# Two heads' query products in one slot, with the fifth product split over the two halves of the array

## The diff under test

Both heads' queries of a half are made in one slot: a_1 and b_1 in slot 0, a_0 and b_0 in slot 6; slots 1 and 7 have no filler any more. For each head the first four products stay as they are. The fifth, which took all 128 rows, now takes 64: head A's on the lower half of the array and head B's on the upper half, one right behind the other. Head B's weights for the upper half are kept in a new tile, st3, so each rounding of the second weight tile on ScalarE is split in two instructions of 64 rows. Where ScalarE copies the query jobs out of PSUM is not changed: b_1 in slot 1, b_0 in slot 7.

```diff
-    names += ["a_1"] * (u == 0) + ["b_1"] * (u == 1)
+    names += ["a_1", "b_1"] * (u == 0)
...
-    names += ["a_0"] * (u == 6 and nxt) + ["b_0"] * (u == 7 and nxt)
+    names += ["a_0", "b_0"] * (u == 6 and nxt)
...
-            def query(n, c, h, g):
-                if n == 0 and h == 0:
+            def queries(n, c, g):
+
+                if n == 0:
                     pe.wait_ge(c_hi_set, 2 * c + 2)
                     pe.wait_ge(dve_freed, free_at(None, f"cq{c}_1"))
-                if c == 0 and h == 0:
-                    pe.wait_ge(st_rot_hi, 2 * n + 2)
+                if c == 0:
+                    pe.wait_ge(st_rot_hi, 3 * n + 3)
                     pe.wait_ge(st_rot_lo, 2 * n + 2)
-                    pe.wait_ge(st_lat_hi, 2 * n + 2)
+                    pe.wait_ge(st_lat_hi, 3 * n + 3)
                     pe.wait_ge(st_lat_lo, n + 1)
                     pe.wait_ge(dve_freed, free_at(g, "m"))
-                o = open_job(g, f"{'ab'[h]}_{c}")
-                w, s = slice(h * P, (h + 1) * P), half(c)
-                pe.matmul(o, st1_hi[:, n % 2, w], c1_hi[:, s], start=True, stop=False)
-                pe.matmul(o, st1_hi[:, n % 2, w], c1_lo[:, s], start=False, stop=False)
-                pe.matmul(o, st1_lo[:, n % 2, w], c1_hi[:, s], start=False, stop=False)
-                pe.matmul(o, st2[:, n % 2, w], c2_hh[:, s], start=False, stop=False)
-                pe.matmul(o, st2[:, n % 2, w], c2_ll[:, s], start=False, stop=True).then_inc(job_done, 1)
+                s, outs = half(c), []
+                for h in range(2):
+                    w = slice(h * P, (h + 1) * P)
+                    o = open_job(g, f"{'ab'[h]}_{c}")
+                    pe.matmul(o, st1_hi[:, n % 2, w], c1_hi[:, s], start=True, stop=False)
+                    pe.matmul(o, st1_hi[:, n % 2, w], c1_lo[:, s], start=False, stop=False)
+                    pe.matmul(o, st1_lo[:, n % 2, w], c1_hi[:, s], start=False, stop=False)
+                    pe.matmul(o, st2[:, n % 2, w], c2_hh[:, s], start=False, stop=False)
+                    outs.append(o)
+                pe.matmul(outs[0], st2[0:R, n % 2, 0:P], c2_ll[0:R, s], start=False, stop=True).then_inc(job_done, 1)
+                pe.matmul(outs[1], st3[R:P, n % 2, P:2 * P], c2_ll[R:P, s], start=False, stop=True).then_inc(job_done, 1)
...
                 if u == 0:
-                    query(g, 1, 0, g)
-                if u == 1:
-                    query(g, 1, 1, g)
+                    queries(g, 1, g)
...
                 if u == 6 and nxt:
-                    query(g + 1, 0, 0, g)
-                if u == 7 and nxt:
-                    query(g + 1, 0, 1, g)
+                    queries(g + 1, 0, g)
...
-                for st, w in ((st1_hi, wr1), (st2, wr2)):
-                    act.activation(rot_cols(st, n), w, ACT.Copy).then_inc(st_rot_hi, 1)
+                act.activation(rot_cols(st1_hi, n), wr1, ACT.Copy).then_inc(st_rot_hi, 1)
+                act.activation(rot_cols(st2, n)[0:R, :], wr2[0:R, :], ACT.Copy).then_inc(st_rot_hi, 1)
+                act.activation(rot_cols(st3, n)[R:P, :], wr2[R:P, :], ACT.Copy).then_inc(st_rot_hi, 1)
 
             def latent_weights(n, g):
                 o = job(g, "m")
-                for x, st in enumerate((st1_hi, st2)):
-                    act.activation(lat_cols(st, n), o[:, x * P:(x + 1) * P].rearrange("p (a b) -> p a b", a=2),
+                for x, st, rows in ((0, st1_hi, slice(0, P)), (1, st2, slice(0, R)), (1, st3, slice(R, P))):
+                    act.activation(lat_cols(st, n)[rows, :, :], o[rows, x * P:(x + 1) * P].rearrange("p (a b) -> p a b", a=2),
                                    ACT.Copy).then_inc(st_lat_hi, 1)
...
-                pool.wait_ge(st_rot_hi, 2 * n + 2)
+                pool.wait_ge(st_rot_hi, 3 * n + 3)
                 pool.wait_ge(st_rot_lo, 2 * n + 1)
                 low = slice(R, P)
-                pool.tensor_tensor(rot_cols(st2, n)[low, :], wr2[low, :], rot_cols(st2, n)[low, :].bitcast(F32),
+                pool.tensor_tensor(rot_cols(st2, n)[low, :], wr2[low, :], rot_cols(st3, n)[low, :].bitcast(F32),
...
-                dve.wait_ge(st_lat_hi, 2 * n + 2)
+                dve.wait_ge(st_lat_hi, 3 * n + 3)
                 low = slice(R, P)
                 dve.tensor_tensor(lat_cols(st2, n)[low, :, :], o[low, P:2 * P].rearrange("p (a b) -> p a b", a=2),
-                                  lat_cols(st2, n)[low, :, :].bitcast(F32), ALU.subtract).then_inc(st_lat_lo, 1)
+                                  lat_cols(st3, n)[low, :, :].bitcast(F32), ALU.subtract).then_inc(st_lat_lo, 1)
```

More of the change, by code:

```diff
@@ L177, in build @@
         st2 = sb("st2", [P, 2, ST_W], F32R)
+        st3 = sb("st3", [P, 2, ST_W], F32R)
         y = sb("y", [P, T, D])
@@ L649, in _ @@
             key(0, None)
-            query(0, 0, 0, None)
-            query(0, 0, 1, None)
+            queries(0, 0, None)
             pe.wait_ge(ld_id, 3 * UNF)
@@ L919, in rotary_weights @@
             def rotary_weights(n):
-                pool.wait_ge(st_rot_hi, 2 * n + 1)
+                pool.wait_ge(st_rot_hi, 3 * n + 1)
                 pool.tensor_tensor(rot_cols(st1_lo, n), wr1, rot_cols(st1_hi, n).bitcast(F32), ALU.subtract
                                    ).then_inc(st_rot_lo, 1)
-                pool.wait_ge(st_rot_hi, 2 * n + 2)
+                pool.wait_ge(st_rot_hi, 3 * n + 3)
                 pool.wait_ge(st_rot_lo, 2 * n + 1)
                 low = slice(R, P)
-                pool.tensor_tensor(rot_cols(st2, n)[low, :], wr2[low, :], rot_cols(st2, n)[low, :].bitcast(F32),
+                pool.tensor_tensor(rot_cols(st2, n)[low, :], wr2[low, :], rot_cols(st3, n)[low, :].bitcast(F32),
                                    ALU.subtract).then_inc(st_rot_lo, 1)
```

## The program it belongs to

```python
c_q = hidden_states @ w_q_down                      # 1024 x 192
q_nope = (c_q @ w_q_up_nope)                        # 32 heads x 128
q_rope = _apply_rope(c_q @ w_q_up_rope)             # 32 heads x 64
c_kv = hidden_states @ w_kv_down                    # 1024 x 64
k_rope = _apply_rope(hidden_states @ w_k_rope)      # 1024 x 64
q_lat = jnp.einsum('bhsd,hdr->bhsr', q_nope, wuk)
scores = einsum(q_lat, c_kv) + einsum(q_rope, k_rope)
probs = softmax(where(causal, scores / sqrt(192), min))
out_lat = einsum(probs, c_kv)
out = einsum(out_lat, wuv)
return out @ w_out
```

## Where the time went without the edit

| | |
|---|---|
| median of three runs | 789.06 us (787.2 to 790.03) |
| the profiled execution's own time | 787.56 us |
| its span | 785.8 us |
| TensorE products busy | 751.3 us (96%), 4249 instructions |
| VectorE busy | 480.2 us (61%) |
| ScalarE busy | 449.6 us (57%) |
| GpSimd busy | 396.5 us (50%) |
| share of TensorE in the chain that ended last | 90% |
| granted TensorE clock, mean | 0.992 |

### One profiled run, no edit

How to read it: one execution, slowest core, us unless ns; L and a number is a source line. 1 busy time by engine, 2 the same in 40 slices (tenths; PEclk the granted TensorE clock), 3 DMA queues, 4 the chain that set the end, 5 groups by cost and what they waited for, 6 DMA issues and landing times.

```text
span 785.8 us, 12506 instructions
## 1 busy us (share of the span) xinstructions
PE 751.3 (96%) x4249; PEld 557.6 (71%) x4249; DVE 480.2 (61%) x1201; ACT 449.6 (57%) x1004; POOL 396.5 (50%) x336
## 2 busy tenths in 40 slices
PE   7869999999999999999999999999999999989696
PEld 3458686868777776868686878778686868675585
DVE  1556474757666565747475666656574757567765
ACT  2447566556566575655656665656565656554433
POOL 1244655646463636465564646363656546450361
PEclk9979999999999999999999999999999999999999
DMA  8323512020120203030201102020203010100002
GB/s 294 90 78 124 180 30 92 25 83 25 34 76 28 87 22 94 15 99 17 88 28 45 59 28 88 28 88 21 95 15 94 21 58 27 40 20 29 1 2 107
DMA packets 22592, 48.59 MB, mean 62 GB/s; under 512 B 4864, under 2 KB 5760, under 8 KB 22272
## 3 DMA queue, kind: packets, MB, share of 16 engines
q1 hardware_dynamic: 22528, 47.78, 19.4%
HBM read 35.83 MB, written 2.23 MB: 48 GB/s over the span
## 4 chain that ended last, share of the span: by engine, by line
PE 90%; DVE 5%; ACT 2%; DMA 1%; issue 1%; SPq 0%; POOL 0%; ACTq 0%; DVEq 0%
PE bank_ps L527 17%; PE bank_ps L518 16%; PE bank_ps L503 10%; PE bank_ps L507 9%; PE bank_ps L505 9%; PE bank_ps L550 4%; PE bank_ps L552 4%; PE bank_ps L551 4%; PE bank_ps L468 2%; PE bank_ps L536 2%; PE bank_ps L484 2%; PE bank_ps L486 2%; PE bank_ps L487 2%; PE bank_ps L485 2%; PE bank_ps L488 2%; PE bank_ps L641 1%
## 5 line engine op out<-in xcount | busy, mean ns | idle before, releaser
L1054 DVE CUSTOM_DVE_ANT_0 bank_ps<-bank_ps,maskrow 128x128 f32<-128x128 f32 (+7 forms) x256 | 195.8, 765 | 196.2 <-PE bank_ps L507 195.9
L805 ACT ACTIVATE probs_sb<-bank_ps,low_col 128x128 f32<-128x128 f32 (+7 forms) x256 | 190.0, 742 | 113.9 <-DVE low_col L1054 109.6
L794 ACT ACTIVATE turned<-bank_ps 128x512 f32<-128x512 f32 (+1 forms) x192 | 104.4, 544 | 147.1 <-PE bank_ps L518 145.0
L518 PE MATMUL bank_ps<-id,probs_sb 128*128 128x128 f32 x1152 | 169.2, 274 | 0.2 <-ACT probs_sb L805 0.2
L518 PEld LDWEIGHTS bank_ps<-id,probs_sb 128*128 128x128 f32 x1152 | 138.7, 141 | 14.2 <-ACT probs_sb L805 0.5
L527 PE MATMUL bank_ps<-turned,values 128*64 128x512 f32 (+3 forms) x768 | 141.1, 496 | 0.0
L954 POOL TENSOR_TENSOR q_lo<-raw,q_hi 128x512 fp32r<-128x512 f32 x62 | 79.8, 1287 | 116.1 <-ACT q_hi L768 113.9
L503 PE MATMUL bank_ps<-key_hi,q_hi 128*128 128x512 f32 (+5 forms) x384 | 118.5, 363 | 9.9 <-DMA key_lo<-key_lo 6.6
L503 PEld LDWEIGHTS bank_ps<-key_hi,q_hi 128*128 128x128 f32 x384 | 70.9, 190 | 61.0 <-ACT probs_sb L805 24.6
L507 PE MATMUL bank_ps<-key_hi,q_lo 128*128 128x512 f32 (+5 forms) x384 | 110.8, 343 | 0.0
L505 PE MATMUL bank_ps<-key_lo,q_hi 128*128 128x512 f32 (+5 forms) x384 | 110.7, 342 | 0.0
(11 more groups left out here) (153 smaller groups left out, 962.0 us busy)
## 6 DMA issues: line engine op xcount, KB each, us to landing
qw_sb<-in_qw SPq DMA_DIRECT2D x16, 576.0 KB, 5.5
ow_sb<-in_ow SPq DMA_DIRECT2D x16, 576.0 KB, 4.7
swp<-raw SPq DMA_DIRECT2D x128, 64.0 KB, 2.0
att<-inv_rows SPq DMA_DIRECT2D x64, 128.0 KB, 2.9
y<-in_x SPq DMA_DIRECT2D x1, 2048.0 KB, 9.2
out<-turned SPq DMA_DIRECT2D x8, 256.0 KB, 2.0
turned<-in_xT SPq DMA_DIRECT2D x4, 256.0 KB, 4.4
cos_sin<-in_tables SPq DMA_DIRECT2D x1, 1024.0 KB, 9.7
```

Source lines behind the costliest of these rows:

```text
L518: mm = pe.transpose(o[:, (j - 4 * c) * P:(j - 4 * c + 1) * P], probs(unit)[:, j * P:(j + 1) * P], id32[:, :])
L794: act.activation(turned(unit, 0), o[:, 0:n * P].rearrange("p (j q) -> p j q", j=n), ACT.Copy).then_inc(act_freed, 1)
L805: act.activation(by_piece(probs(u), u), score_ps(u), ACT.Exp, scale=-1.0, bias=low_col[:, u:u + 1], accum_out=sum_col[:, u // 8, column(u) ...
L1054: dve.tensor_tensor_reduce(out=o, in0=o, in1=by_piece(maskrow[:, S - width(u):], u), scale=-SCALE, scalar=BIG, op0=ALU.add, op1=ALU.min, a ...
```

## Timing with the edit

Slower: a run takes 6.4% more time than it did.

The changed kernel took 839.02 us in the median (837.53 to 843.27), against 789.21 us before: a ratio of 1.0644, 95% interval 1.0597 to 1.0691. The forecast of 818 us had the side right and the size wrong; 50 us were lost, not 29.

What follows compares the result with a forecast made beforehand. TensorE was taken to bound the kernel. 789.06 us, less 7.4 for paired products, plus 8 for shape changes, 24 for b_1's copy and 4.5 for b_0's, gave 818 us, between 806 and 827, with chance 0.90 for slower.

Steps and rivals of the forecast that it cites:

- TensorE bounds the kernel and nothing hides a stop of it: Whole kernel: TensorE is busy for 96% of the span, so its standing still for b_1's copy has nothing to hide it.
- The bank that t0_0 gets, and whose copy it waits for: Slot 2: t0_0's transposes get b_1's bank and wait for ScalarE's late copy, 1.5 us per head pair, 24 us in all.
- the extra weight rounding: Slot 1 on ScalarE, ahead of b_1's copy: a third rounding instruction, put at 0.1 us more before the copy.
- The same wait behind b_0 in slots 6 to 8: Slots 6 to 8: the first output product waits for b_0's copy, 0.3 us, 15 times, 4.5 us.
- The 64-row pair as a draw: Query pairs on TensorE: side-by-side products save at most 7.4 us; array shape changes cost 0.25 us per pair, 8 us.

## Review

### Why the prediction was right in kind and too small in size

The main cause is TensorE standing still for a PSUM bank. The transposes, queries and outputs take three banks in turn, and each job waits for the copy that empties the job three places before. With b_1 moved ahead of t15_0, the transposes of t0_0 get b_1's bank, but ScalarE's copy of b_1 still stood one slot later, behind a put-down, an exponential and three weight roundings. The waits on this copy and on that of b_0 come to 24.3 + 9.2 = 33.5 us in the trace. With only the two copies moved into the slot of the products, the kernel took 794.36 instead of 839.02 us, both waits were gone, and the time per head pair fell from 45.54 to 42.94 us (42.80 before).

Point by point:

- **TensorE bounds the kernel and nothing hides a stop of it: right.** The 2.74 us that a head pair got longer are all found on TensorE: 1.84 at t0_0, 0.55 at the output product of slot 8, 0.33 at the two slots with the 64-row sections, and some 0.02 spread over the rest.
- **The bank that t0_0 gets, and whose copy it waits for: right. Its size: too small.** The prediction had 1.5 us, 16 times, 24 us. The trace has 1.84 us against the start it would have had, 14 times, and about 1 us for the last head pair: 27 us. The term that was mis-sized is the extra weight rounding. It was put at 0.1 us and cost 0.33: the copy started 1.68 us after the put-down, where 1.35 had been worked out without it. Splitting the second rounding in two of 64 rows does not halve them: the second starts 0.32 us behind the first and the copy 0.33 behind the second, where the 128-row one ahead of them had passed ScalarE on after 0.20. The last head pair, which has none of the three roundings, is a test that the kernel brings along: there the copy started 0.84 us after the put-down instead of 1.68, and TensorE's recorded wait was 0.82 instead of 1.67 us. The other part is 0.15 us from the end of the copy to TensorE's start, which had been left out.
- **The same wait behind b_0 in slots 6 to 8: right, size too small.** 0.3 us were forecast, 4.5 in all; it is 0.55 us over the start before (recorded wait 0.66), 8 us in all.
- **The 64-row pair as a draw, 7.4 us saved against 8 spent: too kind.** The pair does run side by side: both start within 0.01 us, and a lone one holds the array as long as the two. But the way in costs 0.09 us, the pair itself 0.42 to 0.43 and the way out 0.11. From the last full product before it, a section takes 0.17 to 0.18 us more than the two full products (0.91 us instead of 0.74 to the second product after in one slot, 1.09 instead of 0.91 in the other). The prediction had this net price at 0.02. In the stalled kernel, putting the fifth product back on 128 rows shortened the period by 0.37 us; without the stalls by only 0.14, 42.94 to 42.80, since 0.22 us of it vanish in a wait of the output product for GpSimd that was there before. Over the whole kernel that is 2.0 us; the medians, 794.36 against 792.07 us, are too close together to show it by themselves.
- **The clock: a stop was priced at its own length, and the clock stood in the sum at nothing. This is the largest miss, about 10 us.** The mean granted clock went from 0.992 to 0.980. Three of the 14 periods (from one head pair to the next) contain a stretch at half clock (1.2 GHz) that begins 1.6 to 1.9 us after the end of one of the stops at t0_0; they are 3.2, 1.6 and 1.6 us longer than the others. With full fifth products and the stops kept, four periods were longer in the same way and the clock was 0.972; with the stops gone, no period was. (The first period has such a stretch in every kernel, the one before included, behind TensorE's wait of some 6 us for the key; it is no part of the loss.) So in the later periods it is the stops, not the 64-row products, that bring the half clock. Another 3.4 us, worked out from clocks of 0.65, 0.78, 0.68 and 0.75 in four stretches of 3 us, lie in the end part, and these are not shown to come from the stops: the two slow stretches there follow a wait for GpSimd (1.66 us) and one for ScalarE (2.59 us), which the kernel before has too, at full clock behind them. The slow stretch behind the second of these waits is there in all three kernels whose copies were moved as well, the one behind the first in none of them. What brings the two stays open. The Trainium skill, page "TensorE: Matmul & The Clock Gate", in its Part 1, describes the clock as gated by how busy TensorE has been of late, with half rate as the lower state. The trace agrees as far as the level goes: 0.50 of the full clock in the slow stretches, and each of those in the periods lies behind a wait of TensorE.

The sum by terms: waits 27 + 8, the 64-row sections 5 (31 of them, 0.33 us for two), half clock 10: 50 us of span, as measured (835.8 against 785.8). Against the forecast that is 3 us more for the one wait, 3.5 for the other, 4.5 for the 64-row sections and 10 for the clock, together the 21 us by which 818 was too low. The step that failed is not the path but its pricing. A stop was taken to cost its own length only, though some stops are followed by work at half clock, and the clock is half of the miss. The splitting of an instruction by rows and the change of the array's shape were each taken as smaller than they are.

The Trainium skill, page "TensorEngine Tiling (Array Packing)", section "Key Properties", says that a change of tiling mode drains TensorE and that different tiles can load weights and multiply in parallel. The trace agrees for the products, with 0.01 us between the two starts, and it fits the drain, with 0.09 and 0.11 us lost at the two changes. The weights load in parallel too, both from 446.94 us. And the trace shows what is lost at a change: the weights of the last full product before the pair load from 446.40, 0.22 us ahead of their product (446.62), while those of the pair (446.94) and of the full product behind it (447.37) load only when the product itself starts.

### What to carry to other kernels

When a job moves earlier in a ring of banks, move the copy that empties it too, in the in-order queue of the engine that does it: count three (or however many) jobs back from every job behind the move, and see where that one's copy stands. Two half-height products side by side save one product's time and pay for two changes of the array's shape; here a pair of 512 columns saved 0.23 us and paid 0.41 (several pairs in a row would share the two changes; that was not tried). And price a stop of a saturated TensorE with more than its own length, as some of them cost a stretch at half clock as well: here the 14 stops of 1.7 us lengthened the periods by 6.5 us in this way, about 0.5 us each on average.

### What was not expected of the hardware

- A ScalarE copy of 64x128 takes as long as one of 128x128 (durations 0.30 and 0.31 us), and two of 64 rows into different tiles started 0.32 us apart where the one ahead of them took 0.20. The two halves held ScalarE for 0.65 us together, twice the full duration of the one copy that they replace.
- Not each stop is followed by a slow stretch: of 14 stops of 1.7 us inside the periods three were, in the profiled run, for about 3 us in two cases and nearly 7 in the third (174.3 to 181.1). The kernel's runs spread accordingly, from 837.53 us at a clock of 0.980 to 843.27 at 0.974.
- A lone 64-row product of 512 columns between 128-row ones costs 0.39 us more than the 128-row product that it replaces (0.62 instead of 0.23), so half the rows alone cost far more than all of them.
